# x added by accumulating transfers and the residual moved one step forward in a graph attention layer

### What is the reference?

```python
Wh = jnp.matmul(h, W)                                    # h is x
Wh1 = jnp.matmul(Wh, a[:, :, :F, :]); Wh2 = jnp.matmul(Wh, a[:, :, F:, :])
e = jax.nn.leaky_relu(Wh1 + Wh2, negative_slope=0.2)     # one value per row and head
att = jax.nn.softmax(jnp.where(adj == 0, NEG_INF, e), axis=-1) * adj
h_prime = jnp.matmul(att, Wh)
x = _layernorm(x + jax.nn.elu(h_prime), axis=-1)
```

### What does the change do?

The rows of x are no longer held: after ScalarE's exponential, GpSimd issues a transfer that adds x from HBM onto the exponentials in place (`accum_op`), in place of SyncE's load of `x_row` and VectorE's `add_x`; the constant -1 of elu, which the layer norm takes out again, is left away. The residual of tiles 0 and 1 begins within its own block's attention product and that of tiles 2 and 3 a step earlier than before. ScalarE reads adjT as integers, and VectorE's cast is gone. On VectorE `exponents` and `scales` of tiles 0 to 2 stand ahead of the split of tile 3, `scale_rows` of group 0 ahead of the last head sum, and `scale_rows` of groups 2 to 5 no longer wait for the factors of tile 3. In the last block ScalarE takes both halves of the last tile ahead of the norms. The diff, cut to its core:

```diff
...
 Wh_low = sb("Wh_low", [P, T, D], F32R)
-adjT_raw = sb("adjT_raw", [P, T, N])
+adjT_raw = sb("adjT_raw", [P, T, N], I32)
 adjT_high = sb("adjT_high", [P, T, N], F32R)
...
 adj_row = sb("adj_row", [P, T, N])
-x_row = sb("x_row", [P, T, D])
+W_stage = sb("W_stage", [P, T, D])
 z = sb("z", [P, T, D])
...
 HP_AFTER = [3, 4, 6, 8]
+COUNTED = [(0, 1), (2,), (3,), ()]
 def over_batches(batch):
...
     def batch(b, first, last):
         for t in range(T):
             n = T * b + t
-            if t == 2:
-                sp.wait_ge(wide_ready, b + 1)
-                sp.dma_start(wide_flat[:], wide_rows[:]).then_inc(wide_moved, 16)
             if (t < T - 2 or not last) and not (first and t < 2):
...
                 load_xT(n + 2, t % 2)
-            if not first:
-                sp.wait_ge(residual_ready, n - T + 1)
-                load_x(n, t)
-                if t > 0:
-                    store(n - T - 1, t - 1)
             if not last:
-                for u in range(2 * t, min(2 * t + 2, T)):
+                for u in COUNTED[t]:
                     sp.wait_ge(cnt_ready, T * b + u + 1)
...
                 load_adjT(n + T, t)
-        if not first:
-            store(T * b - 1, T - 1)
+            if t == 2:
+                sp.wait_ge(wide_ready, b + 1)
+                sp.dma_start(wide_flat[:], wide_rows[:]).then_inc(wide_moved, 16)
+            if not first:
+                store(n - T, t)
...
     split_xT(split_place(2)[0], 0, 1)
+    def elu_exp(b, m, t, start, place=e_place):
+        act.wait_ge(z_ready, 8 * b + HP_AFTER[t])
+        if not start:
+            act.wait_ge(sq_ready, m - 1)
+        below_zero(m, t, place)
+        exp_z(m, t, place)
     def batch(b, first, last):
         for t in range(T):
             n = T * b + t
-            if not first:
-                act.wait_ge(z_ready, 8 * (b - 1) + HP_AFTER[t])
-                if t > 1:
-                    act.wait_ge(sq_ready, n - T - 1)
-                below_zero(n - T, t)
-            if not (first and t < 2) and (t < T - 1 or not last):
+            if t == 0 and not first:
+                square(n - T, 0)
+            if t == 1 and not first or t == 2 or t == 3 and not last:
                 act.wait_ge(Wh_done, 2 * n)
                 split_xT(xT_high[:, (t + 1) % 2, :, :], (t + 1) % 2, 2 * b + (t + 1) // 2)
-            if not first:
-                exp_z(n - T, t)
-            act.wait_ge(adjT_float, n + 1)
+            act.wait_ge(adjT_loaded[t], 16 * (b + 1))
             if not first:
...
             nc.scalar.activation(adjT_high[:, t, :], adjT_raw[:, t, :], ACT.Copy).then_inc(adjT_high_ready, 1)
-            for u in range(2 * t, min(2 * t + 2, T)):
+            for u in COUNTED[t]:
                 act.wait_ge(adj_loaded[u], 16 * (b + 1))
...
                                      accum_out=adj_sq_sum[:, u:u + 1]).then_inc(adj_sq_ready, 1)
-            if not first and t > 0:
-                normalise(n - T - 1, t - 1)
+            if t == T - 1:
+                softmax_exp(b, 0)
             for h in range(HALVES):
...
                 if h == 0 and not first:
-                    square(n - T, t)
-                if h == 0 and t == T - 1:
-                    softmax_exp(b, 0)
-        if not first:
-            normalise(T * b - 1, T - 1)
+                    if t < 2:
+                        elu_exp(b - 1, n - T + 2, t + 2, False)
+                    normalise(n - T, t)
+                    if t < T - 1:
+                        square(n - T + 1, t + 1)
+        if not last:
+            act.wait_ge(Wh_done, 2 * (T * b + T))
+            split_xT(xT_high[:, 1, :, :], 1, 2 * b + 2)
         softmax_exp(b, 1)
+        for t in range(2):
+            elu_exp(b, T * b + t, t, first)
     over_batches(batch)
...
+    elu_exp(b, m + 2, 2, True, e_place_last)
+    square(m, 0, e_place_last)
+    def last_tile(h):
         cols = slice(h * BANK, (h + 1) * BANK)
...
             .then_inc(exp_ready, 1)
-        if h == 0:
-            normalise(m + 1, 1)
-    square(m + 2, 2, e_place_last)
-    square(m + 3, 3, e_place_last)
+    last_tile(0)
+    last_tile(1)
+    normalise(m, 0)
+    for t in range(1, T):
+        square(m + t, t, e_place_last)
 @block.vector
 def _(dve):
...
                                 ALU.subtract).then_inc(xT_low_ready, 1)
-    def adjT_to_float(b, t):
-        dve.wait_ge(adjT_loaded[t], 16 * (b + 1))
-        nc.vector.tensor_copy(adjT_raw[:, t, :], adjT_raw[:, t, :].bitcast(I32)).then_inc(adjT_float, 1)
     def split_adjT(n, t):
...
                                 accum_out=cnt[:, 0, t:t + 1]).then_inc(cnt_ready, 1)
-    def add_x(b, m, t, place=e_place):
-        dve.wait_ge(exp_ready, m + 1)
-        dve.wait_ge(x_loaded[t], 16 * (b + 1))
-        nc.vector.scalar_tensor_tensor(place[t], place[t], -1.0, x_row[:, t, :],
-                                       ALU.add, ALU.add).then_inc(residual_ready, 1)
-    def residual_sum(m, t, place=e_place):
-        dve.wait_ge(residual_ready, m + 1)
+    def residual_sum(b, m, t, place=e_place):
+        dve.wait_ge(x_added[t], 16 * (b + 1))
         nc.vector.scalar_tensor_tensor(z[:, t, :], z[:, t, :], 0.0, place[t], ALU.max, ALU.add,
...
     def scale_rows(b, g, first):
         t, h = HP_ORDER[g]
-        if g < 2:
-            dve.wait_ge(softmax_step, SOFTMAX_STEPS * (2 * b + 1))
+        if g in (0, 6):
+            dve.wait_ge(softmax_step, SOFTMAX_STEPS * (2 * b + (1 if g == 0 else 2)))
         dve.wait_ge(hp_done, 8 * b + g + 1)
...
     def batch(b, first, last):
         for t in range(T):
             n = T * b + t
-            if not (first and t < 2) and (t < T - 1 or not last):
+            if t == 1 and not first or t == 2 or t == 3 and not last:
                 split_xT(n + 1, (t + 1) % 2, xT_high[:, (t + 1) % 2, :, :], xT_low[:, (t + 1) % 2, :, :])
-            if not first:
-                add_x(b - 1, n - T, t)
-                residual_sum(n - T, t)
-            adjT_to_float(b, t)
-            for u in range(2 * t, min(2 * t + 2, T)):
+            if not first and t < T - 1:
+                residual_sum(b - 1, n - T + 1, t + 1)
+            for u in COUNTED[t]:
                 count_neighbours(b, T * b + u, u, first and u == 0)
             split_adjT(n, t)
-            if t == 1:
+            if t == 2:
                 dve.wait_ge(adj_sq_ready, T * (b + 1))
...
             if t == T - 1:
+                exponents(b, 0, first)
+                scales(b, 0, first)
                 dve.wait_ge(wide_moved, 16 * (b + 1))
...
             split_Wh(n, t, 0, first)
-            if t == T - 1:
-                exponents(b, 0, first)
-                scales(b, 0, first)
             split_Wh(n, t, 1, first)
-            sum_heads(n, t)
+            if t < T - 1:
+                sum_heads(n, t)
+        scale_rows(b, 0, first)
+        sum_heads(T * b + T - 1, T - 1)
+        scale_rows(b, 1, first)
         exponents(b, 1, first)
-        scale_rows(b, 0, first)
-        scale_rows(b, 1, first)
+        scale_rows(b, 2, first)
         scales(b, 1, first)
-        dve.wait_ge(softmax_step, SOFTMAX_STEPS * (2 * b + 2))
-        for g in range(2, 4 if last else 8):
-            scale_rows(b, g, first)
+        scale_rows(b, 3, first)
+        place = e_place_last if last else e_place
+        scale_rows(b, 4, first)
+        scale_rows(b, 5, first)
+        residual_sum(b, T * b, 0, place)
+        if not last:
+            scale_rows(b, 6, first)
+            split_xT(T * b + T + 1, 1, xT_high[:, 1, :, :], xT_low[:, 1, :, :])
+            scale_rows(b, 7, first)
     over_batches(batch)
...
-    add_x(b, m, 0, e_place_last)
-    residual_sum(m, 0, e_place_last)
-    scale_rows(b, 4, False)
-    add_x(b, m + 1, 1, e_place_last)
-    residual_sum(m + 1, 1, e_place_last)
-    scale_rows(b, 5, False)
     scale_rows(b, 6, False)
-    add_x(b, m + 2, 2, e_place_last)
+    residual_sum(b, m + 1, 1, e_place_last)
+    tail_mean(1)
     scale_rows(b, 7, False)
-    residual_sum(m + 2, 2, e_place_last)
...
             .then_inc(rstd_ready, 1)
+    def add_x(m, t, place=e_place):
+        pool.wait_ge(exp_ready, m + 1)
+        pool.dma_start(place[t], x[m, :, :], accum_op=ALU.add).then_inc(x_added[t], 16)
     def batch(b, first, last):
         for t in range(T):
             n = T * b + t
-            for u in range(2 * t, min(2 * t + 2, T)):
-                row_bounds(T * b + u, u, first and u == 0)
             if not first:
                 inverse_std(n - T, t)
+            for u in COUNTED[t]:
+                row_bounds(T * b + u, u, first and u == 0)
+            if not first and t < 2:
+                add_x(n - T + 2, t + 2)
+        for t in range(2):
+            add_x(T * b + t, t, e_place_last if last else e_place)
     over_batches(batch)
-    for t in range(T):
-        inverse_std(T * (B - 1) + t, t)
+    m = T * (B - 1)
+    add_x(m + 2, 2, e_place_last)
+    inverse_std(m, 0)
+    for h in range(HALVES):
```

(64 more changed lines are left out.)

### What does the profiler show before the change?

How to read it: one execution, slowest core, us unless ns; L and a number is a source line. 1 busy time by engine, 2 the same in 40 slices (tenths; PEclk the granted TensorE clock), 3 DMA queues, 4 the chain that set the end, 5 groups by cost and what they waited for, 6 DMA issues and landing times.

```text
span 1934.8 us, 28813 instructions
## 1 busy us (share of the span) xinstructions
PE 1879.7 (97%) x8201; PEld 1536.1 (79%) x8201; DVE 1487.4 (77%) x2873; ACT 978.0 (51%) x1488; POOL 275.5 (14%) x1033
## 2 busy tenths in 40 slices
PE   9999999999999999999999999999999999999995
PEld 7878888888888888888888888888788888888884
DVE  7767777777777777777777777777777777777776
ACT  5445554455544455544455445554445554445545
POOL 0111111111111111111111111111111111111112
PEclk9999999999999999999999999999999999999998
DMA  7333434344443444434353334443344443335322
GB/s 299 112 118 137 168 131 135 125 146 163 136 135 125 152 146 152 146 117 143 136 173 127 134 127 143 163 145 132 120 158 139 154 144 126 134 136 173 136 89 91
DMA packets 99237, 274.01 MB, mean 142 GB/s; under 512 B 15120, under 2 KB 16144, under 8 KB 99088
## 3 DMA queue, kind: packets, MB, share of 16 engines
q1 hardware_dynamic: 99216, 273.74, 41.4%
HBM read 206.57 MB, written 67.11 MB: 141 GB/s over the span
## 4 chain that ended last, share of the span: by engine, by line
DVE 40%; PE 33%; ACT 15%; issue 10%; ACTq 1%; DVEq 0%; DMA 0%; POOL 0%; SPq 0%
PE hp_ps L316 7%; PE hp_ps L318 6%; DVE z L511 6%; PE Wh_ps L281 6%; PE Wh_ps L279 6%; PE Wh_ps L280 6%; ACT z L375 6%; DVE xT_low L483 6%; DVE e_buf L506 6%; DVE Wh_a L525 5%; ACT Wh_high L439 5%; DVE head_sum L530 5%; DVE Wh_low L521 5%; DVE adjT_raw L488 2%; ACT adj_sq L433 2%
## 5 line engine op out<-in xcount | busy, mean ns | idle before, releaser
L279 PE MATMUL Wh_ps<-W_high,xT_high 128*128 128x512 f32 x2000 | 778.1, 389 | 0.0
L280 PE MATMUL Wh_ps<-W_high,xT_low 128*128 128x512 f32 x2000 | 778.0, 389 | 0.0
L281 PE MATMUL Wh_ps<-W_low,xT_high 128*128 128x512 f32 x2000 | 778.0, 389 | 0.0
L279 PEld LDWEIGHTS Wh_ps<-W_high,xT_high 128*128 128x128 f32 x2000 | 375.4, 188 | 78.3 <-DVE xT_low L483 0.3
L280 PEld LDWEIGHTS Wh_ps<-W_high,xT_low 128*128 128x128 f32 x2000 | 375.5, 188 | 78.0
L281 PEld LDWEIGHTS Wh_ps<-W_low,xT_high 128*128 128x128 f32 x2000 | 375.5, 188 | 77.7
L316 PE MATMUL hp_ps<-Wh_high,adjT_high 128*128 128x512 f32 x1024 | 406.4, 397 | 31.6 <-DVE z L580 26.2
L318 PE MATMUL hp_ps<-Wh_low,adjT_high 128*128 128x512 f32 x1024 | 400.6, 391 | 0.0
L425 ACT ACTIVATE adjT_high<-adjT_raw 128x512 fp32r<-128x512 f32 x128 | 81.0, 633 | 597.5 <-DVE adjT_raw L488 597.5
L521 DVE TENSOR_TENSOR Wh_low<-Wh_ps,Wh_high 128x512 fp32r<-128x512 f32 x254 | 175.7, 692 | 229.7 <-ACT Wh_high L439 225.9
L316 PEld LDWEIGHTS hp_ps<-Wh_high,adjT_high 128*128 128x128 f32 x1024 | 193.2, 189 | 92.6 <-DVE z L580 38.5
(11 more groups left out here) (91 smaller groups left out, 1374.7 us busy)
## 6 DMA issues: line engine op xcount, KB each, us to landing
x_row<-in_x SPq DMA_DIRECT2D x128, 512.0 KB, 3.3
out<-z SPq DMA_DIRECT2D x127, 512.0 KB, 2.9
xT_raw<-in_xT SPq DMA_DIRECT2D x126, 512.0 KB, 4.2
adj_row<-in_adj SPq DMA_DIRECT2D x128, 256.0 KB, 3.1
adjT_raw<-in_adjT SPq DMA_DIRECT2D x128, 256.0 KB, 3.5
x_row<-in_W SPq DMA_DIRECT2D x4, 512.0 KB, 8.3
z<-in_W SPq DMA_DIRECT2D x3, 512.0 KB, 6.8
xT_raw<-in_xT SPq DMA_DIRECT2D x8, 128.0 KB, 7.1
```

The costliest lines, as they stand in the source:

```text
L279: nc.tensor.matmul(to, high, W_high[:, k, cols], start=(k == 0), stop=False)
L280: nc.tensor.matmul(to, low, W_high[:, k, cols], start=False, stop=False)
L281: return nc.tensor.matmul(to, high, W_low[:, k, cols], start=False, stop=(k == K - 1))
```

### How long did it take before?

| what | before |
|---|---|
| time, median of 3 runs | 1935.84 us (1935.07 to 1936.54) |
| profiled execution: its time, its span | 1936.64 us, 1934.8 us |
| TensorE (PE) busy | 1879.7 us, 97%, 8201 matmuls |
| VectorE (DVE) busy | 1487.4 us, 77% |
| ScalarE (ACT) busy | 978.0 us, 51% |
| GpSimd (POOL) busy | 275.5 us, 14% |
| one addition of x on VectorE (L506, x126) | 1.22 us |
| one cast of adjT on VectorE (L488) | 0.42 us |
| mean granted TensorE clock | 0.994 of full speed |

### Faster or slower?

New time over old: 0.9768, so faster.

The changed kernel takes 1890.76 us (median of 4 runs, 1889.54 to 1892.72) against 1936.0 us before: a ratio of 0.9768, 95% interval 0.9751 to 0.9785. The profiled execution's span fell from 1934.8 to 1891.0 us, by 43.8 us; the mean granted clock is 0.994 in both.

A forecast was written before the change was run, and what follows sets the result against it. The prediction took the kernel as bound by TensorE, busy 1879.7 of 1934.8 us. Its sum was 1935.8 - 34 (attention product gap) - 4 (tail) = 1898, taken as 1900 us for leftovers, range 1890 to 1920.

The forecast's parts named there:

- the gap at the fifth group: Attention product: TensorE's wait for bank 0 (1.29 us instead of 0.23) vanishes, bank free some 4 us early; 34 us with slow matmul.
- the new order of VectorE: Attention product: group 0's factors a tile earlier and its scaling ahead of the last head sum free bank 0 in time.
- off the path: VectorE: the deleted casts and additions, 6.6 us per block, only give room and are not counted as gain.
- The size per block: Attention product: about 1.17 us of TensorE lost per block, 29 x 1.17 = 34 us to be gained.
- the slow matmul behind it: Attention product, after the fifth group's wait: the first matmul takes 0.50 us instead of 0.39, counted in the 1.17 us.
- The transfers of x: Accumulating loads from GpSimd land in 4 to 6 us; VectorE may wait 2 us before tile 0's residual sum, TensorE unaffected.
- The rival: Accumulating transfers land after 20 us or more, TensorE waits 2 us per block for xT's split: 2000 us; slower 0.08.
- The tail: After the last matmul: both halves go first, two added transfers give back part; about 17 instead of 21 us, 4 gained.

### Why the time fell inside the range, and where the reasoning missed

**The main cause.** Before the change TensorE lost about 1.4 us in each block of 59.4 us, because VectorE came late to the attention product: it emptied the first bank 8.4 us after the product's start, where TensorE wanted it at 7.25, and it delivered the count of wide rows, on which TensorE branches, only 1.3 us ahead of the product. What made VectorE late enough was a round trip: ScalarE waited for VectorE's cast of adjT (597.5 us in all, 3.8 us idle in a tile's step), VectorE then 0.70 us for ScalarE's answer and 0.74 us for the first half of Wh, which ScalarE reached only after that. Deleting the cast alone, with every other part of the kernel as before, took 1889.4 us against 1890.8 for the whole change (ratios to before 0.9759 and 0.9768, with overlapping intervals): it is enough for the whole gain. The cast's own 0.42 us would not have sufficed, by an estimate from these rows: the bank came 1.1 us too late, and 1.44 of the 1.86 us of that round trip are VectorE's two waits. No run took the waits away and kept the work.

Deleting the cast is enough, but not the only way. With the cast, the additions and the residual left as before, VectorE's new order in the attention product together with an earlier count took 1892.5 us. The changed kernel with the cast alone put back was not run, so how much of its gain would stay there is not shown.

**That the gap at the fifth group would vanish: held.** TensorE's distance between two starts there fell from 1.29 to 0.23 us. Bank 0 was free 2.7 us after the product's start, 4.5 us before it was wanted (4 were predicted).

**That the new order of VectorE does it: held only as one of several ways.** With nothing but VectorE's order in the attention product changed, the kernel took 1899.4 us, some 37 us less. But with the old order put back into the changed kernel it took 1891.1 us, no loss. The step that failed is the one that called the deleted casts and additions "off the path" and counted 6.6 us of VectorE's work as mere room. It priced the cast by its 0.42 us and did not follow who waits for it. The page before has the cast on the chain of work that ended last, and TensorE as only a third of that chain:

```profile
DVE 40%; PE 33%; ACT 15%; issue 10%; ACTq 1%; DVEq 0%; DMA 0%; POOL 0%; SPq 0%
PE hp_ps L316 7%; PE hp_ps L318 6%; DVE z L511 6%; PE Wh_ps L281 6%; PE Wh_ps L279 6%; PE Wh_ps L280 6%; ACT z L375 6%; DVE xT_low L483 6%; DVE e_buf L506 6%; DVE Wh_a L525 5%; ACT Wh_high L439 5%; DVE head_sum L530 5%; DVE Wh_low L521 5%; DVE adjT_raw L488 2%; ACT adj_sq L433 2%
```

The chain shows where to look, not what a deletion is worth: the additions have 6% of it (L506), and the run that deleted the cast alone kept them. VectorE's busy share shows nothing of this: without the cast it is 76%, before 77%.

**The size per block: too small by a term left out.** The prediction had 1.17 us a block, 34 us; the 29 blocks from block 2 on gave 40.2 us, 1.39 each. The gap at the fifth group and the slow matmul behind it were sized rightly: from the starts of matmuls they gave 34.1 us. The term left out is the entry of the attention product, where in one block the distance fell from 0.35 to 0.23 us and the next from 0.31 to 0.23, 5.0 us over the 29 blocks; the last 1.1 us are not traced. With the count moved ahead as well as the order, the time fell from 1899.4 to 1892.5 us, 3.7 us of it in these blocks, and the entry's gap to 0.23 us, so that term belongs to the late count.

**That 1890.8 us lies in the range is in part luck.** It is 0.8 us above the lower end of 1890. The entry and the 2.6 us that came ahead of block 2 were not in the sum; the 3 us by which the tail fell short hide a part of them.

**The transfers of x: no help to the time.** The prediction put their landing at 4 to 6 us and VectorE's wait at 2; they took 6.1 us, and VectorE waited 2.96 us ahead of tile 0's sum in one block, with no wait of TensorE. With VectorE's old order put back into the changed kernel VectorE waited even 396.0 us in all for these landings, and the time stayed at 1891.1 us. With x loaded plainly and added by VectorE in the changed kernel the blocks took the same 58.03 us, and the time was 1888.1 us. The rival, that late landings would block TensorE, did not come true: TensorE needs nothing from behind that wait for a whole tile.

**The tail: too optimistic.** 4 us were predicted (21 to 17), 1.0 came (20.8 to 19.8). Both halves of the last tile went first as foreseen, and the last exponential ended 5.9 us after the last matmul; but the transfer that followed took 5.8 us to land. With the addition back on VectorE the tail was 16.1 us, so those landings cost 3.7 us.

**The step forward of the residual alone** (order, addition and cast put back) gave 1913.5 us, half of the gain; with ScalarE again waiting 597.4 us for the cast the count again ended only 1.3 us ahead of the attention product, and the entry's gap grew to 0.68 us. The 29 blocks give 16.3 of the 24.9 us between the spans; the tail gives 4.8 and the first blocks the rest. Which of the three parts put back made VectorE late is not shown by this run. Not tried: the accumulating transfers alone in the kernel before.

### What carries over to other kernels?

When an engine that is only three quarters busy is late, look for a round trip and not only for the work: a short operation on it, on which a second engine waits before the first can go on, can cost the waits of both (here 0.42 us of work and 1.44 us of VectorE's waits in a tile's step). Price a deleted operation by who waits for it, in the list of waits. And where several parts of a change each give slack for the same gap, their gains do not add up: here the order alone gave 37 us, the missing cast alone 47, and the whole change 45. Each needs a run alone.

### What did the runs show of the hardware?

- A branch of TensorE on a value that VectorE computes: where the value came late, the first matmul behind the branch started 1.27 to 1.32 us after the reduction that gave it ended (988.75 to 990.02, 994.85 to 996.17, 1006.31 to 1007.63), and the next distance was 0.31 in place of 0.23 us. Where the value was 2.5 us ahead or more, the gap was the usual 0.23 us. In the changed kernel the value was late in one of 29 blocks, 1.27 us ahead, and that block alone had a gap, of 0.65 us. The Trainium skill's page "Advanced Engine Details and Errata", section "Control Flow Timing", gives about 108 ns for a compare-and-branch; the 1.3 us hold more than that (the wait, the last three matmuls of Wh, which stand behind the same wait, the read of the value, the first loads), and no run here parts them.
- The accumulating transfers moved 67.12 MB in 19.9% of the DMA engines' time, the others 206.62 MB in 33.3%: 3.4 against 6.2 MB per per cent, so an accumulated byte held the engines 1.8 times as long. With the same rows loaded plainly the plain queue's share rose from 33.3 to 44.0%, so the same 67.12 MB took 10.7% in place of 19.9%. Whether the accumulating or GpSimd's queue is what costs is not parted here. From issue to landing they took 6.1 us, plain loads of the same rows by SyncE in the changed kernel 5.9 us, where the kernel before had 3.3; so the landing is long for both. The Trainium skill's page "DMA: Bandwidth & Descriptors", section "Anatomy of one DMA — SWDGE (gpsimd) path", fits 2.0 us plus the bytes at 436 GB/s for a transfer from GpSimd, an estimate of 3.2 us for 512 KB; the trace shows 6.1 us, with other transfers under way, and the measurement decides.
- ScalarE's conversion took 0.62 us from int32 (the kernel before without the cast) and 0.63 us from float32 (the kernel before), and VectorE's subtraction from int32 0.69 us as from float32: the cast that stood ahead of them saved neither anything.
